# TensorE matmuls of a weight by a weight in 20 waits behind the loop

### What does this kernel compute?

```python
x = x + softmax(q(rms(x)) @ k(ctx).T) @ v(ctx) @ wo          # heads of 64, S = 77
h = _mha(_ln(x), _ln(x), mq, mk, mv, causal=True);  x = x + h @ m_proj_w + m_proj_b
h = _mha(_ln(x), ctx,    cq, ck, cv, causal=False); x = x + h @ c_proj_w + c_proj_b
h = relu(_ln(x) @ f_w1 + f_b1) @ f_w2 + f_b2;       x = x + h
```

### What does the change do?

Twenty steps named `fill.I.N` are put into TAIL's order for PE, from the place before `qs2.0` of batch 1 to the place before `f2.0` of batch 2. Each takes a PSUM bank, runs N matmuls of the weight `mq` by itself (128 by 128 weights, 256 columns) into it, and gives the bank back. Nothing reads the result. N adds up to 285 matmuls. HEAD, LOOP and the lists of the other engines are as before.

```diff
-    "ct": {"bank": 1, "split": 1}, "ka": {"bank": 1}, "va": {"bank": 1},
+    "fill": {"bank": 1}, "ct": {"bank": 1, "split": 1}, "ka": {"bank": 1}, "va": {"bank": 1},
...
+pv0.2@2:5 turn.2.0@1:3 turn.2.1@1:6 tr0.0.3@2:1 q1.2@1:4 stat.2.1@1 pv0.3@2:7 qs2.1@1:6243 fill.0.14@1:5
+qs2.0@1:6017 ln.1@2 wo.0@2:4 wo.1@2:3 stat.1.0@2 norm.2.0@1 fill.1.16@1:5 mt.2@1:7 turn.1.0@2:3 turn.1.1@2:6
+norm.1.0@2 stat.1.1@2 sk2.0@1:1257 k1@2:6 q1.1@2:5 norm.2.1@1 sk2.1@1:7014 pv.2.0@1:3 qsB.1@2:1206 pv.2.1@1:7
+stat.3.0@1 v1@2:4 ln.2@1 norm.3.0@1 proj.2.0@1:3 qsB.0@2:7521 proj.2.1@1:0 fill.2.11@1:4 turn.3.0@1:6 qsA@2:7051
+turn.3.1@1:6 stat.3.1@1 fill.3.6@1:3 h.2@1:6 h.0@1:7 h.1@1:0 norm.3.1@1 h.3@1:6 norm.1.1@2 fill.4.7@2:3 mt.1@2:4
+skB@2:1450 f2.0@1:6 skA.0@2:4127 f2.1@1:5 pv.1.0@2:4 stat.2.0@2 skA.1@2:0215 fill.5.21@2:3 pv.1.1@2:2 fill.6.7@2:3
+proj.1.0@2:6 proj.1.1@2:0 fill.7.18@2:7 turn.2.0@2:3 fill.8.4@2:7 turn.2.1@2:6 fill.9.7@2:7 q1.2@2:4 stat.2.1@2
+fill.10.7@2:7 qs2.1@2:6243 fill.11.15@2:5 qs2.0@2:6017 norm.2.0@2 fill.12.66@2:5 mt.2@2:7 sk2.0@2:1257 norm.2.1@2
+fill.13.15@2:6 sk2.1@2:7014 pv.2.0@2:3 fill.14.10@2:2 pv.2.1@2:7 stat.3.0@2 ln.2@2 norm.3.0@2 fill.15.8@2:2
+proj.2.0@2:3 proj.2.1@2:0 fill.16.13@2:2 turn.3.0@2:6 fill.17.13@2:2 turn.3.1@2:6 stat.3.1@2 fill.18.7@2:2 h.2@2:6
+h.0@2:7 h.1@2:0 norm.3.1@2 h.3@2:6 fill.19.20@2:2 f2.0@2:6 f2.1@2:5
...
+                    elif n == "fill":
+                        have("mq")
+                        s = take_bank(u)
+                        for _ in range(step[2]):
+                            ins = pe.matmul(bank(s)[:, 0:C], wh["mq"][:, 0, 0:P], wh["mq"][:, 0, :], start=True, stop=True)
+                        ins.then_inc(free[s], 1)
+                        pe.sem_inc(full[s], 1)
```

### What does the profiler show before the change?

How to read it: one execution, slowest core, us unless ns; L and a number is a source line. 1 busy time by engine, 2 the same in 40 slices (tenths; PEclk the granted TensorE clock), 3 DMA queues, 4 the chain that set the end, 5 groups by cost and what they waited for, 6 DMA issues and landing times.

```text
span 4952.5 us, 142533 instructions
## 1 busy us (share of the span) xinstructions
PE 4727.5 (95%) x46392; PEld 3870.7 (78%) x46392; DVE 3405.4 (69%) x8771; ACT 3941.1 (80%) x16437; POOL 540.4 (11%) x847
## 2 busy tenths in 40 slices
PE   7998999999999999999999999999999999999996
PEld 7986877787778777877787777777777777777775
DVE  3446767776777677767776777677767776777674
ACT  2247888888888888888888888888888888888883
POOL 0000111111111111111111111111111111111100
PEclk9999999999999999999999999999999999999997
DMA  6640000000000100000000000000010000000100
GB/s 225 214 165 20 21 27 25 23 21 27 25 23 21 27 25 23 21 27 25 22 21 27 25 21 22 27 25 21 23 27 25 21 23 27 25 21 23 27 17 7
DMA packets 219919, 181.12 MB, mean 37 GB/s; under 512 B 111312, under 2 KB 203920, under 8 KB 219856
## 3 DMA queue, kind: packets, MB, share of 16 engines
q1 hardware_dynamic: 219856, 180.29, 12.3%
HBM read 105.43 MB, written 74.81 MB: 36 GB/s over the span
## 4 chain that ended last, share of the span: by engine, by line
issue 78%; PE 9%; POOL 9%; ACT 2%; DVE 1%; POOLq 0%; DMA 0%; SPq 0%; DVEq 0%
POOL small L912 4%; POOL xr L927 3%; PE ps L1414 3%; PE ps L1416 2%; PE ps L1415 2%; POOL x L933 2%; ACT ps L960 1%; POOLq L911 0%; PE ps L1622 0%; PE ps L1576 0%; PE ps L1481 0%; DVE negmax L1206 0%; DMA keys_of<-kring 0%; PE ps L1594 0%; ACT probs L1050 0%
## 5 line engine op out<-in xcount | busy, mean ns | idle before, releaser
L960 ACT ACTIVATE ps<-ps,negmax 128x77 f32<-128x77 f32 (+2 forms) x6144 | 2088.6, 391 | 101.1 <-DVE negmax L1206 101.1
L960 ACT ACTIVATION_READ_ACCUMULATOR ps<-ps,negmax 128x1 f32 x6144 | 1587.8, 268 | 0.0
L1206 DVE TENSOR_REDUCE negmax<-ps 128x4 f32<-128x308 f32 (+2 forms) x1792 | 943.3, 562 | 637.5 <-PE ps L1518 410.7
L912 POOL TENSOR_TENSOR small<-small 128x1 f32<-128x1 f32 (+1 forms) x448 | 266.9, 596 | 4372.7 <-DVE small L1183 2690.2
L1050 ACT ACTIVATE probs<-ps 128x512 f32<-128x512 f32 x768 | 410.7, 600 | 140.1 <-DVE ps L1299 140.1
L1299 DVE TENSOR_TENSOR ps<-ps,causal_keys 128x256 f32<-128x256 f32 (+1 forms) x768 | 347.1, 513 | 116.8 <-PE ps L1594 116.8
L940 ACT COPY probs<-ps 77x512 f32<-77x512 f32 x512 | 278.6, 583 | 154.9 <-PE ps L1561 152.8
L1518 PE MATMUL ps<-k0bd,q0T 128*128 128x154 f32 x2048 | 372.7, 304 | 11.4 <-DVE aTl L1201 11.0
L1518 PEld LDWEIGHTS ps<-k0bd,q0T 128*128 128x128 f32 x2048 | 289.8, 191 | 76.1 <-issue 50.6
L1414 PE MATMUL ps<-xTh,hi_wq 128*128 128x256 f32 x1024 | 307.2, 300 | 5.2 <-issue 4.4
L1414 PE MATMUL ps<-hi_wo,coTh 128*128 128x256 f32 x1024 | 297.2, 290 | 15.2 <-ACT ps L960 15.2
(11 more groups left out here) (227 smaller groups left out, 12663.6 us busy)
## 6 DMA issues: line engine op xcount, KB each, us to landing
keys_of<-kring SPq DMA_DIRECT2D x128, 154.0 KB, 1.9
k0bd<-keys_of SPq DMA_DIRECT2D x128, 154.0 KB, 3.3
v<-values_of SPq DMA_DIRECT2D x64, 308.0 KB
xin<-x_dram SPq DMA_DIRECT2D x64, 256.0 KB, 2.7
values_of<-vring SPq DMA_DIRECT2D x64, 256.0 KB
x<-x_dram SPq DMA_DIRECT2D x64, 256.0 KB, 2.7
out<-xr SPq DMA_DIRECT2D x64, 256.0 KB, 2.2
cross_keys<-kcring SPq DMA_DIRECT2D x32, 308.0 KB, 2.4
```

What stands on the lines that cost most here:

```text
L912: nc.gpsimd.tensor_tensor(rstd[:, stage, ts], veps[:, stage, ts], minus_half[:, ts], ALU.pow).then_inc(rstd_ready[stage], 1)
L960: ins = nc.scalar.activation(scores, scores, ACT.Exp, bias=negmax[w][:, t, h:h + 1], accum_out=sums[w][:, t, h:h + 1])
L1206: nc.vector.tensor_reduce(dst, bank(s)[:, 0:heads * width].rearrange("p (h k) -> p h k", h=heads), AX_X, ALU.max, negate=True).then_inc(ma ...
```

### How fast was the old version?

| What | Value |
| --- | --- |
| time, median of 3 runs | 4951.64 us (4947.16 to 4955.5) |
| time of the profiled execution, and its span | 4954.36 us, 4952.5 us |
| busy PE, ScalarE, VectorE | 4727.5 us (95%), 3941.1 us (80%), 3405.4 us (69%) |
| PE busy and granted clock, 3000 to 4500 us | 1453.77 us of 1500, clock 1.00 |
| PE busy and granted clock, 4780 to 4800 us | 19.80 us of 20, clock 1.00 |
| the same, 4800 to 4820 us | 17.28 us of 20, clock 0.91 |
| the same, 4820 to 4840 us | 16.43 us of 20, clock 0.74 |
| the same, 4840 to 4860 us | 17.14 us of 20, clock 1.00 |
| the same, 4860 to 4880 us | 15.99 us of 20, clock 0.91 |

### What was expected?

The prediction took the end to be bound by a chain between PE, ScalarE and VectorE with PE's clock lowered. A gain of 16 us less 3 us for fills gave 13 us, so 4938.5 us, range 4931 to 4948 us.

### Faster or slower?

The kernel needs nearly the same time, 0.37% less.

The kernel with the fills takes 4934.3 us (median of 7 runs, 4930.33 to 4936.63), and the kernel before 4951.72 us (7 runs, 4947.16 to 4955.59). The ratio is 0.9963, with a 95% interval of 0.9952 to 0.9975. That is 17.4 us less.

A forecast was written before the change was run, and what follows sets the result against it.

The forecast's parts named there:

- a chain that hands over between the engines: Behind the loop, no engine is full; the last batches hand over between PE, ScalarE and VectorE, PE at a lowered clock.
- the most to be had: From 4820 us to the end, PE's busy time would shrink by its lost clock share, 21.5 us at most.
- 16 us: Behind the loop, the gain expected from a full clock before the cost of the fills is taken off.
- The quarter: About a quarter of the 21.5 us isn't on the chain: steps under a long ScalarE stretch, and modelled ends that overlap.
- 3 us on fills that end late or start slow: In PE's waits, one or two fills starting slow and ending late, plus small pauses at banks and semaphores, cost 3 us.
- The largest fill: 66 matmuls behind 4880 us: 7.9 us in a wait of 8.26 us, fitting only at the full clock.
- the feared case: Behind 4880 us, fills at half clock: the 66 matmuls take 15.2 us, 6.9 us past their wait.
- The strongest way to a slower kernel: Clock stays at half despite the fills; 15.8 us extra behind 4880 us, end about 4974 us; slower by over 0.2%: 0.07.
- the feared cost: In PE's long waits, one or two fills start slow and end late, part of the 3 us cost.

### Why was the prediction right?

**What bounds the tail.** The prediction said that behind the loop the time is set by a chain that hands over between the engines, with PE's part of it at a lowered clock. That was right. The granted clock of the kernel before was 0.55 from 4880 to 4900 us, 0.50 to 4920 us and 0.70 to the end; with the fills it is 1.00 in the last 48.5 us. Below, the tail is the time from the start of `qs2.1` of batch 1, just ahead of the first fill, to the end, in the profiled executions. Its four stretches begin there and at `mt.1`, `qs2.1` and `mt.2` of batch 2.

**The main cause.** The gain of 17.4 us comes from TensorE's clock. The added matmuls fill PE's waits, the clock stays at its upper level (2.4 GHz) where it used to fall to the lower one (1.2 GHz), and the real matmuls on the chain run faster: the same row of 16 takes 1.03 us in place of 1.92. The tail shrank from 134.15 to 117.39 us. With the same 20 steps in place, but one matmul in each, the kernel took 4950.97 us against 4953.79 for the kernel before on that chip, a ratio whose interval (0.9987 to 1.0005) includes no change, and the clock was down again, at 0.50 to 0.89 by stretch. The waits of the chain stayed as they were in the two handovers compared: 2.79 us and 0.93 us in both kernels. The Trainium skill ("TensorE: Matmul & The Clock Gate", section "What's actually happening") says that the default state is the throttled one and that activity releases it. The granted clock agrees: 0.50 to 0.89 in the four stretches of the tail before, 1.00 in all four with the fills.

**The size of the gain.** The prediction took PE's busy time by the share of the clock that was lost, 21.5 us, as the most to be had, and counted on 16 us, since part of it lies under other engines. The tail gave 16.8 us net. The quarter was an estimate that no row gave, and that it came so close is partly luck. The same working for each stretch of the tail gives 4.0, 6.0, 1.4 and 10.7 us, and 3.7, 3.9, 0.6 and 8.6 us came. While ScalarE runs its row of 64 activations (the third stretch) a doubled clock brought 0.6 of 13 us, but of the 5.3 us by which the gain stays under this sum only 0.8 lie there, and 4.2 in the second and fourth. One place of the second shows how: twelve products took 1.2 us less, and the step that waits for VectorE behind them started 0.7 us sooner.

**The cost, the term that was mis-sized.** The prediction put 3 us on fills that end late or start slow. The trace shows about 0.2 us. Of the long handovers that were compared one by one, only one is longer by reason of its fill: 1.91 us between two steps where it was 1.73. The largest fill, 66 matmuls, was reckoned at 7.9 us in a wait of 8.26 us. It ran for 8.18 us, from 4884.12 to 4892.30 us, and the wait still had 0.73 us left, because the step ahead of it ends sooner at the full clock and the wait had grown to 8.84 us. The clock never fell, so the feared case, fills that run at half the clock and overrun, did not arise. The small cost makes 2.8 us of the 4.2 us by which the time came out under the predicted 4938.5 us, and 1 us is gross gain above the 16 us. How near the fills are to costing something was measured: with four more matmuls in each, 9.6 us of PE work, the tail grew by 2.4 us.

**The other side.** The strongest way to a slower kernel was a clock that stays down in spite of the fills. It didn't happen in the change. Nor did it where only the last 14 fills kept their matmuls: there the clock was 0.60 between 4884 and 4888 us, when the first of them ran, and 1.00 in the next 4 us. That fill of 7 matmuls took 1.86 us in place of 1.10, and the step behind it started 0.7 us late: the feared cost, once. The last stretch took 35.52 us, against 35.47 us with all fills.

**Part by part.** With only the first six fills at full length the first stretch took 41.03 us at clock 1.00 and the last 43.90 us at 0.64. With only the other fourteen the first took 46.39 us at 0.85 and the last 35.52 us at 1.00. With all fills they took 40.98 and 35.47 us, and in the kernel before 44.63 and 44.09 us. The clock has to be held in each part by the fills of that part.

### What carries over to other kernels?

Where a pipeline drains, look at the granted clock in the windows of the drain. If it is down while PE has steps on the critical chain, PE's busy time there by the lost share of the clock is an estimate of the most that matmuls without a reader can give back; 16.8 of 21.5 us came here. Size each fill by the wait that PE has before that step and stop just short of it: what outlasts a wait on the chain delays the step behind it, unless another engine's work hides it. Don't expect much where another engine's long row of work sets the end.

### What did the runs show of the hardware?

- PE's clock falls to its lower level after waits that are not long: in the kernel before it was 1.00 from 4870 to 4882 us and 0.50 in the next 4 us, and the longest wait of the 20 us before that point was 2.79 us. At about 4865 us it had fallen after nothing longer than 1.56 us in 20 us (1.00 up to 4864 us, 0.61 in the next 4 us).
- Where it falls isn't fixed by the program. At the same steps, the kernel before held the clock through waits of 1.56 and 1.01 us, and the one with the late fills alone, with waits of 1.45 and 0.80 us there, dropped to 0.51. So the stretch around it that takes 44.63 us in one takes 46.39 us in the other, and a comparison of parts should use stretches in which the clock is either held or down throughout.
- 285 added matmuls, 34 us of PE time at 0.12 us each, cost about 0.2 us on the chain, as far as its handovers were compared.
